# Two-layer recurrent and attention block: query and key stacks built by DRAM scratch in place of TensorE products, with new instruction orders

### What is the reference?

```python
xn = layernorm(x)                                  # x: (4, 512, 128)
s  = scan(xn)                                      # layer 0: 16 states, h = exp(dt*A)*h + dt*B*x, y = C.h + D*x
g  = silu(block(xn))                               # 16 heads of 8, causal; then 8 experts, F = 512, exact gelu, top 2
x  = x + s * g
xn = layernorm(x)
# layer 1
q, k, v = split(xn @ Wqkv.T + bqkv)                # 16 heads of 8
scores  = q.k * 8**-0.5 + pos_bias, only at listed lags
s  = (softmax(scores) @ v * sigmoid(xn @ Wgate.T + bgate)) @ Wout.T + bout
g  = silu(experts(xn))                             # 8 experts, F = 512, exact gelu, top 2
x  = x + s * g
```

### What does the change do?

The parts are written to DRAM and read back in stacked form (`part`, `stk` on SyncE's queue): six writes and twelve reads in layer 0, six writes and twelve reads for each half in layer 1 (three parts of queries and three of keys each; a part that is used in several rows is read once for each). `spread_pair`, `read_pair` and the `spread` matrices are gone. In layer 0 the projections run once over all 512 tokens. The stack has now eight rows for each head; the rows of the maxima are set to minus one on the side of the keys, and zero, later the maxima, on the side of the queries. `mparts` moves from VectorE to GpSimd and the read-out of `turn` from VectorE to ScalarE, with one identity product more in each `turn`. ScalarE's function tables are loaded at stated places (`table`, 20 of them; the profile of before has 16 loads). The load of `front` is cut in two. The bias rows (`bias`) and the first states of the recurrence stand early in the new orders. The list of TensorE holds 50 fill products at 20 places; it held 58 at 38.

```diff
 ORDER = { "SP":
-        weights:0,3 ... rest weights:0,0 weights:0,5 weights:0,1 bcw bcl:2 bcl:0 bcl:1 ...
+        x:0 x:1 front:0 front:1 rows bias:0 rest part:0,0,1,0 part:0,0,1,1 part:0,0,0,0 part:0,0,0,1 part:0,0,1,2
+        stk:0,0,1,0 stk:0,0,1,1 part:0,0,0,2 stk:0,0,0,0 stk:0,0,1,2 stk:0,0,0,1 bcw stk:0,0,0,2 bcl:0 bcl:1 bcl:2
+        bias:6 weights:0,0 ... weights:0,7 bias:7,0 bias:7,1 bias:7,2 bias:7,3 bcl:3 ...
 "PE":
-        bvec fill:4 turnhh:0 fill:2 qk:0,0 turnhh:1 projv:0,0 fill:1 qk:0,1 projv:0,1 stack:0,0,0 stack:0,0,1 fill:2
-        ... stack:0,1,7 fill:2 max:0,0 fill:2 max:0,1 bc max:0,2 max:0,3 turn:0,0,0 delta ...
+        bvec turnhh:0 turnhh:1 projv:0,0 kproj:0 projv:0,1 qproj:0 turnx:0 fill:3 bc fill:2 delta fill:21 bias:5,0
+        bias:5,1 fill:5 max:0,0 max:0,1 fill:2 max:0,2 fill:1 max:0,3 turn:0,0,0 max:0,4 max:0,5 turn:0,0,1 fill:1
 "DVE":
+        zeros norm:0,0 norm:0,1 norm:1 bvec hh:0 hh:1 rates norm:2 projv:0,0 projv:0,1 kres:0 qk:0 bias:12 q2:0 dt
+        bias:2 bias:4 bias:5,0 bias:5,1 max:0,0 max:0,1 max:0,2 max:0,3 stB:0 max:0,4 max:0,5 stB:1 max:0,6 max:0,7
+        stB:2 scan:0 scan:1 stC:0 stC:1 max:0,8 ...
...
+                def part_out(l, a, qk, part):
+                    sync.wait_ge(((q_head, q_mid, q_last), (k_head, k_mid, k_last))[qk][part][l], a + 1)
+                    ...
+                    sync.dma_start(part_scr(l, a, qk, part), (qpart, kpart)[qk][part][:, cols])\
+                        .then_inc(part_written[qk][part], 16)
+                def stack(l, a, qk, part):
+                    ...
+                    sync.wait_ge(part_written[qk][part], 16 * (l + a + 1))
+                    dst = (queries0, keys0)[qk] if l == 0 else keys1[:, :, 1 - a, :] if qk else queries1[:, :, tile(a)]
+                    src = part_scr(l, a, qk, part).rearrange("(r t) c -> r t c", t=PAIRS)
+                    for row in (Q_PARTS, K_PARTS)[qk][part]:
+                        sync.dma_start(dst[row:P:ROWS], src).then_inc(stacked1[a] if l else stacked0, 16)
...
-                def spread_pair(l, a, t):
-                    ...
-                    for i in range(3):
-                        nc.tensor.matmul(ps[:, bank, 0:HW], spread[r, e, 1, i, :], kpart[i][r, ks], ...)
-                    for i in range(3):
-                        ins = nc.tensor.matmul(ps[:, bank, HW:HW + qs.stop - qs.start], spread[r, e, 0, i, :], ...)
...
                 def max_scores(l, f):
-                    stack_wait(pe, l, a, t)
+                    stack_wait(pe, l, a)
...
                 def turn_maxima(l, a, g):
+                    nc.tensor.matmul(ps[:, SMALL_BANK, :].rearrange("p (t c) -> p t c", t=2), ident_bf[:],
+                                     queries0[:, 2 * g:2 * g + 2, half(a)], start=True, stop=False, ...)
                     for i in range(2 * HT):
                         ins = nc.tensor.matmul(ps[:, SMALL_BANK, tile(i)], maxP[:, g % 2, i, :], ident_bf[:], ...)
...
-                def read_pair(l, a, t):
-                    act.wait_ge(stack_ps[l], PAIRS * a + t + 1)
-                    ...
+                def minus_maxima(l, a, g):
+                    act.wait_ge(small_ps, small("turn", l, a, g))
+                    nc.scalar.copy(queries0[:, 2 * g:2 * g + 2, half(a)],
+                                   ps[:, SMALL_BANK, :].rearrange("p (t c) -> p t c", t=2)).then_inc(small_free, 1)
```

More of the change, by code:

```diff
@@ L21 @@
 K_PARTS = ((0, 2, 5), (1, 4), (3,))
+ROWS = 8
+TOP_HIGH, TOP_LOW = 6, 7
+MINUS_ONES = -(1.0 + 0xBF80 / 2.0 ** 23)
+TABLES = ("exp_and_others", "natural_log_exp_and_others", "gelu_and_others")
 MIDS = 16
@@ new lines @@
+        stk:0,0,1,0 stk:0,0,1,1 part:0,0,0,2 stk:0,0,0,0 stk:0,0,1,2 stk:0,0,0,1 bcw stk:0,0,0,2 bcl:0 bcl:1 bcl:2
+        bias:6 weights:0,0 weights:0,1 weights:0,2 weights:0,3 weights:0,4 weights:0,5 weights:0,6 weights:0,7
+        bias:7,0 bias:7,1 bias:7,2 bias:7,3 bcl:3 bcl:4 bcl:5 bcl:6 bcl:7 bcl:8 bcl:9 bcl:10 bcl:11 bcl:12 bcl:13
+        bcl:14 bcl:15 weights:1,0 weights:1,1 weights:1,2 weights:1,3 weights:1,4 weights:1,5 weights:1,6 part:1,0,1,0
+        part:1,0,0,0 part:1,0,0,1 weights:1,7 part:1,0,1,2 part:1,0,1,1 part:1,0,0,2 stk:1,0,1,0 stk:1,0,0,0
@@ L41 @@
+        stk:1,0,0,1 stk:1,0,1,2 stk:1,0,1,1 part:1,1,1,0 part:1,1,0,1 part:1,1,0,2 part:1,1,1,1 part:1,1,0,0
+        part:1,1,1,2 stk:1,0,0,2 stk:1,1,1,0 stk:1,1,0,2 stk:1,1,0,0 stk:1,1,1,2 stk:1,1,1,1 stk:1,1,0,1 store:0
+        store:1
     """,
     "PE": """
-        bvec fill:4 turnhh:0 fill:2 qk:0,0 turnhh:1 projv:0,0 fill:1 qk:0,1 projv:0,1 stack:0,0,0 stack:0,0,1 fill:2
-        stack:0,0,2 stack:0,0,3 turnx:0 stack:0,0,4 stack:0,0,5 stack:0,0,6 stack:0,0,7 fill:2 stack:0,1,0
-        stack:0,1,1 fill:1 stack:0,1,2 fill:1 stack:0,1,3 fill:1 stack:0,1,4 fill:1 stack:0,1,5 fill:1 stack:0,1,6
@@ L46 @@
[L46 to L65, removed]
@@ L71 @@
[L71 to L80, removed]
@@ new lines @@
+        out:0,0,0 pv:0,1 max:0,10 fill:1 max:0,11 fill:1 unit:0,4 fill:1 unit:0,5 out:0,0,1 max:0,12 fill:1 unit:0,6
+        pv:0,2 unit:0,7 max:0,13 out:0,0,2 fill:1 max:0,14 pv:0,3 max:0,15 turn:0,1,0 max:0,16 fill:1 out:0,0,3
+        max:0,17 max:0,18 flatT:0,0 fill:2 unit:0,8 attout:0,0 unit:0,9 fill:1 unit:0,10 fill:1 unit:0,11 turn:0,1,1
+        max:0,19 pv:0,4 max:0,20 turnh:0 max:0,21 pv:0,5 max:0,22 turn:0,1,2 max:0,23 unit:0,12 out:0,1,0 fill:2
+        unit:0,13 unit:0,14 turn:0,1,3 fill:1 unit:0,15 pv:0,6 unit:0,16 unit:0,17 route:0,0 pv:0,7 unit:0,18
@@ new lines @@
+        unit:0,19 pv:0,8 unit:0,20 out:0,1,1 unit:0,21 pv:0,9 unit:0,22 wT:0 unit:0,23 pv:0,10 mm1:0,0,0 mm1:0,0,1
+        out:0,1,2 mm1:0,0,2 mm1:0,0,3 pv:0,11 b2:0 mm1:0,0,4 mm1:0,0,5 mm1:0,0,6 out:0,1,3 mm1:0,0,7 mm1:0,0,8
+        mm1:0,0,9 flatT:0,1 mm1:0,0,10 mm2:0,0,0 mm2:0,0,1 attout:0,1 mm2:0,0,2 mm2:0,0,3 mm2:0,0,4 mm1:0,0,11
+        mm1:0,0,12 mm1:0,0,13 mm1:0,0,14 mm1:0,0,15 mm1:0,0,16 mm1:0,0,17 mm1:0,0,18 turnh:1 mm1:0,0,19 mm1:0,0,20
+        route:0,1 mm1:0,0,21 mm1:0,0,22 mm1:0,0,23 mm2:0,0,5 mm1:0,0,24 mm2:0,0,6 mm2:0,0,7 mm2:0,0,8 mm2:0,0,9
@@ new lines @@
+        mm2:1,0,31 max:1,4 tp:0 mm2:1,1,0 mm2:1,1,1 mm2:1,1,2 mm2:1,1,3 mm2:1,1,4 mm2:1,1,5 tp:1 tp:2 mm2:1,1,6
+        mm2:1,1,7 mm2:1,1,8 tp:3 tp:4 pv:1,0 max:1,5 mm2:1,1,9 mm2:1,1,10 mm2:1,1,11 max:1,6 out:1,0,0 max:1,7 pv:1,1
+        mm2:1,1,12 tp:5 mm2:1,1,13 max:1,8 out:1,0,1 mm2:1,1,14 mm2:1,1,15 tp:6 pv:1,2 mm2:1,1,16 tp:7 max:1,9
+        mm2:1,1,17 mm2:1,1,18 mm2:1,1,19 tp:8 pv:1,3 max:1,10 out:1,0,2 mm2:1,1,20 max:1,11 mm2:1,1,21 mm2:1,1,22
+        mm2:1,1,23 tp:9 tp:10 max:1,12 pv:1,4 max:1,13 out:1,0,3 tp:11 tp:12 max:1,14 pv:1,5 max:1,15 flatT:1,0 tp:13
@@ L104 @@
-        stack:1,1,1 upd:1,0 stack:1,1,2 stack:1,1,3 stack:1,1,4 stack:1,1,5 stack:1,1,6 osb:1,0,1 stack:1,1,7
-        mm1:1,1,1 mm1:1,1,2 mm1:1,1,3 mm1:1,1,4 mm1:1,1,5 tp:6 mm1:1,1,6 mm1:1,1,7 exp1:7 exp1:8 osb:1,0,2 exp1:9
-        exp1:10 tp:8 osb:1,0,3 tp:10 exp1:11 exp1:12 exp1:13 osb:1,1,0 exp1:14 tp:12 exp1:15 osb:1,1,1 tp:14 upd:1,1
-        osb:1,1,2 osb:1,1,3
+        table:1 pads:0 pads:1 rates turnhh:0 turnhh:1 norm qk:0 kmid:0 turnx:0 qmid:0 bc delta bias:1 dA:0 dA:1 bias:3
+        dA:2 dA:3 turn:0,0,0 turn:0,0,1 turn:0,0,2 unit:0,0 unit:0,1 turn:0,0,3 unit:0,2 unit:0,3 osb:0,0,0 dA:4 dA:5
@@ new lines @@
+        mm1:0,1,17 mm1:0,1,18 mm1:0,1,19 mm1:0,1,20 mm1:0,1,21 mm1:0,1,22 mm1:0,1,23 mm1:0,1,24 mm1:0,1,25 mm1:0,1,26
+        sout mm1:0,1,27 mm1:0,1,28 mm1:0,1,29 mm1:0,1,30 mm1:0,1,31 turnx:1,0 qk:1,0 qmid:1,0 kmid:1,0 gate:0 upd:0,1
+        mm1:1,0,0 mm1:1,0,1 mm1:1,0,2 mm1:1,0,3 turnx:1,1 mm1:1,0,4 mm1:1,0,5 gate:1 qk:1,1 qmid:1,1 mm1:1,0,6
+        kmid:1,1 mm1:1,0,7 mm1:1,1,0 table:0 rexp:1,0 table:2 mm1:1,1,1 table:0 rexp:1,1 table:2 mm1:1,1,2 mm1:1,1,3
+        mm1:1,1,4 mm1:1,1,5 table:0 exp1:0 exp1:1 exp1:2 upd:1,0 tp:0 exp1:3 exp1:4 tp:2 tp:4 osb:1,0,0 exp1:5
@@ L108 @@
+        osb:1,0,1 exp1:6 exp1:7 tp:6 exp1:8 osb:1,0,2 tp:8 exp1:9 osb:1,0,3 exp1:10 exp1:11 tp:10 osb:1,1,0 exp1:12
+        exp1:13 tp:12 osb:1,1,1 exp1:14 exp1:15 tp:14 osb:1,1,2 table:2 mm1:1,1,6 osb:1,1,3 mm1:1,1,7 upd:1,1
     """,
     "POOL": """
-        consts norm:0 norm:1 klast:0,0 q2:0,1 residual klast:0,1 bias:1 bias:11 pads ystart unit:0,10 unit:0,11
-        stC:0 unit:0,14 unit:0,15 attout:0,0 stC:1 unit:0,18 unit:0,19 stC:2 stC:3 unit:0,22 unit:0,23 stC:4 stC:5
-        stC:6 bias:13 stC:7 stC:8 attout:0,1 stC:9 stC:10 stC:11 stC:12 stC:13 stC:14 stC:15 norm1:0 q2:1,0
@@ L113 @@
-        klast:1,0 norm1:1 q2:1,1 klast:1,1
+        consts qzero norm bias:1 bias:11 klast:0 ystart bias:13 pads residual mparts:0,0,0 mparts:0,0,1 mparts:0,0,2
+        mparts:0,0,3 stC:0 stC:1 mparts:0,1,0 stC:2 mparts:0,1,1 attout:0,0 unit:0,10 unit:0,11 mparts:0,1,2
+        mparts:0,1,3 unit:0,14 unit:0,15 unit:0,18 unit:0,19 qclear unit:0,22 unit:0,23 stC:3 stC:4 attout:0,1 stC:5
```

(85 more changed lines are left out.)

375 lines of the change are left out of this document (168 added, 207 removed).

### What does the profiler show before the change?

One profiled execution on the slowest core, in us unless ns is written; L12 is line 12 of the kernel. 1 busy time (PEld: TensorE's weight loads), 2 busy tenths in 40 slices (PEclk: granted clock), 3 DMA queues, 4 the chain that ended last, 5 costly groups with the idle time before them and its releaser, 6 DMA issues.

```text
span 233.9 us, 5022 instructions; the slowest of 8 cores (226.5 to 233.9 us)
## 1 busy us (share of the span) xinstructions
PE 212.3 (91%) x1794; PEld 151.7 (65%) x1794; DVE 163.3 (70%) x430; ACT 152.1 (65%) x291; POOL 57.9 (25%) x73
## 2 busy tenths in 40 slices
PE   0699999799999898999998989999799999999982
PEld 0276432244333444789997879998699888887861
DVE  5550006869999999989999967555686821398962
ACT  5279440965026998999997427747477767896740
POOL 5214281000001798484642224110010100000000
PEclk9999657999999999999999999999999999999996
DMA  5986500440000468686968597899940000000000
GB/s 103 261 294 189 169 32 11 134 138 0 3 0 0 66 70 181 107 157 77 147 112 169 58 185 144 158 267 311 258 167 1 3 1 3 0 3 0 3 14 11
DMA packets 13176, 23.43 MB, mean 100 GB/s; under 512 B 1440, under 2 KB 2344, under 8 KB 13152
## 3 DMA queue, kind: packets, MB, share of 16 engines
q1 hardware_dynamic: 13152, 23.11, 44.3%
HBM read 22.87 MB, written 0.24 MB: 99 GB/s over the span
## 4 chain that ended last, share of the span: by engine, by line
PE 53%; DMA 17%; DVE 12%; ACT 10%; issue 5%; SPq 1%; POOL 1%; DVEq 0%; ACTq 0%
PE ps L866 10%; DMA bias_kT<-scr 9%; DVE maxq L1371 5%; PE ps L837 5%; PE ps L841 5%; PE ps L776 5%; PE ps L753 4%; PE ps L668 4%; DMA stack_mem<-scr_bc 4%; PE ps L645 3%; PE ps L671 3%; ACT probs_all L997 3%; DMA xcur<-in_x 3%; PE ps L599 2%; PE ps L593 2%
## 5 line engine op out<-in xcount | busy, mean ns | idle before, releaser
L866 PE MATMUL ps<-w2s,mid 128*128 128x128 f32 x384 | 52.3, 281 | 0.4 <-ACT mid L1053 0.4
L866 PEld LDWEIGHTS ps<-w2s,mid 128*128 128x128 f32 x384 | 47.0, 192 | 4.6 <-issue 1.8
L1371 DVE TENSOR_REDUCE maxq<-ps 128x2 f32<-128x256 f32 (+3 forms) x32 | 24.5, 819 | 20.0 <-PE ps L708 19.9
L1053 ACT ACTIVATE mid<-ps,rest 128x256 f32<-128x256 f32 x64 | 26.9, 474 | 10.6 <-PE ps L837 10.5
L837 PE MATMUL ps<-h2T,w1s 128*128 128x256 f32 x128 | 30.2, 384 | 0.8 <-DVE bias_kT L1593 0.8
L1205 POOL TENSOR_TENSOR ssm<-ssm 128x512 f32<-128x512 f32 x16 | 23.6, 1475 | 29.5 <-DVE ssm L1470 29.4
L997 ACT ACTIVATE probs_all<-ps 128x768 f32<-128x768 f32 (+1 forms) x24 | 20.2, 882 | 12.2 <-PE ps L741 11.4
L837 PEld LDWEIGHTS ps<-h2T,w1s 128*128 128x128 f32 x128 | 23.4, 190 | 4.6 <-DVE bias_kT L1593 1.0
L1378 DVE CUSTOM_DVE_ANT_0 ssm<-ps,bias_kT 128x256 f32<-128x256 f32 (+1 forms) x32 | 16.1, 554 | 9.8 <-PE ps L715 7.3
L645 PE MATMUL ps<-ident_bf 128*128 128x512 bf16 x58 | 22.0, 441 | 0.0
L1005 ACT ACTIVATE ssm<-ssm,nmax 128x256 f32<-128x256 f32 (+1 forms) x32 | 17.4, 606 | 7.0 <-DVE nmax L1378 7.0
(11 more groups left out here) (217 smaller groups left out, 337.6 us busy)
## 6 DMA issues: line engine op xcount, KB each, us to landing
stack_mem<-scr_bc SPq DMA_DIRECT2D x16, 512.0 KB, 6.3
w1s<-in_w SPq DMA_DIRECT2D x16, 256.0 KB, 6.9
w2s<-in_w SPq DMA_DIRECT2D x16, 256.0 KB, 8.0
bias_kT<-scr SPq DMA_DIRECT2D x4, 1024.0 KB, 16.4
rest<-in_rest SPq DMA_DIRECT2D x1, 472.0 KB
front<-in_front SPq DMA_DIRECT2D x1, 309.0 KB, 4.7
bias_kT<-in_pos_biasT SPq DMA_DIRECT2D x1, 289.0 KB
xcur<-in_x SPq DMA_DIRECT2D x2, 128.0 KB, 4.2
```

Source lines behind the costliest of these rows:

```text
L866: ins = nc.tensor.matmul(ps[:, out_bank(l, a, e), tile(i)], mid[:, m + P * i:m + P * (i + 1)], w2s[:, e, ft, :], start=(ft == 0 and i == 0 ...
L1053: nc.scalar.activation(mid[:, m:m + HW], ps[:, bank, 0:HW], ACT.Gelu, bias=b1c[:, n:n + 1], scale=1.0).then_inc(mid_ready[0], 1)
L1371: ins = nc.vector.tensor_reduce(maxq[:, t // 2, t % 2, i % HT, :], ps[:, bank:bank + 2, c:c + keys_of(0, i)], AX.X, ALU.max)
```

### What were the times without the change?

| What | Before |
|---|---|
| median of the runs | 236.04 us |
| the profiled execution: span of its slowest core (core 4) | 233.9 us |
| spans of the eight cores | 226.5 to 233.9 us |
| PE busy | 212.3 us (91%), 1794 instructions |
| DVE busy | 163.3 us (70%) |
| ACT busy | 152.1 us (65%) |
| POOL busy | 57.9 us (25%) |
| DMA | 23.43 MB, mean 100 GB/s |

### What was predicted before the run?

TensorE was taken to bound the kernel over most of the span, busy 91% of it. Gains of 6.5 + 8 + 3 less 2.5 made 15 us, so 221 us, 8 times in 10 between 212 and 232.

### What happened to the run time?

Change in run time: -5.1%.

The changed kernel takes 223.31 us (median of four runs, 222.06 to 226.17) beside 234.97 us for the kernel before: ratio 0.949, 95% interval 0.939 to 0.959. It is faster by about 12 us, where 15 us were forecast from the 236.04 us known then. In a later group of runs, unedited, it had the ratio 0.947 (0.931 to 0.963). Medians are of all runs of a kernel, while ratios and means over the eight cores leave out its slow runs, in which the cores of one die took over 1% longer at a lower granted clock, or which were over 1.5% above its fastest.

A forecast was written before the change was run, and what follows sets the result against it.

The forecast's parts named there:

- layer 1: Stack building in layer 1: removing 96 small products from a TensorE without idle time gains about 8 us.
- The step on layer 0's start: Start of layer 0: stacks through DRAM, last part landing near 28 us instead of 34, about 6 to 7 us gained.
- The middle: Between layer 0's start and layer 1: VectorE loses read-out and splitting of turned maxima, early work fills its waits; 3 us gained.
- The 2.5 us to be given back: Four table loads more and a new wait for all twelve reads at once cost 2 to 3 us.
- The way to the other side: Layer 0 reads land near 40 us, delaying maxima; layer 1 trips unhidden: about 242 us; slower by over 2% given 0.08.
- The identity products: In the turns: eight added identity products are paid for by eight fills fewer, at 0.44 us each.

### Why was the prediction right in the sum and wrong in a step?

**The main cause of the gain is layer 1, as forecast.** Building layer 1's stacks took 96 small products in a stage in which TensorE has next to no idle time. From the first expert product to the end the kernel before took 138.7 us and the changed one 128.8 us (medians over the cores), and on one core TensorE's busy time in it fell from 132.13 to 123.17 us. With 96 products of the same shapes put back there, read by nobody, the kernel took 234.18 us instead of 221.5 beside it, 11.1 us more by the mean over the cores, at a clock of 1.00. With the same products in layer 0's wait it took 4.2 us more. With 64 of the 96 cut out of the kernel before, the mean over the cores fell by 4.0 us, while the slowest core did not settle it (ratio 0.989, 0.977 to 1.002).

The forecast put 8 us on these products, and the size was about right. In the kernel before they take 7.0 us from the first of each group to the next other product. In the run with the load, a set between expert products also slowed the products behind it by 0.2 us. If that held for the nine groups too, it makes 8.8 us, by my estimate. The stage's 9.9 us hold 1.2 us of bias rows' products besides, which moved ahead. The load's 11.1 us are more than was removed, as it stood in 13 places. In nine of them a single set of six stood between expert products, at 0.79 us where a set in a row of sets takes 0.50 us.

**The step on layer 0's start failed.** The forecast had the parts ready at 17 to 18 us "as before", the stacks landed at 28, and 6 to 7 us won for an earlier first product of the row maxima. In fact that first product came at 35.5 us and not 31.6 (medians), 3.9 us later than before. Its prices for the two trips were too high (6.3 and 4.2 us assumed, 2.8 and 2.5 measured for 128 KB); what it missed was the order. GpSimd's third key part now stood behind the bias rows, whose inputs land at 15.9 us, and ended at 23.1 us on one core; the rest of the twelve reads of one queue, 0.57 us each to issue, followed it, and the stacks landed at 36.6 us. The bias rows' product held TensorE too, which waited for it until 31.5 us. The orders in the diff had all that: `bias:1 bias:11 klast:0` on GpSimd, one list of issues on the queue. With the key part ahead of the bias rows the first product for the maxima came at 29.1 to 30.6 us on every core, so it is the order that made it late.

The key part itself took 2.85 us, and 1.16 us in the run that moved it ahead of the bias rows. The page "GPSIMD Engine Reference" of the Trainium skill, section "Key points", says that GpSimd "shares its SBUF interfaces with VectorE", with contention when a VectorE instruction has two SBUF inputs. The traces agree in direction at most. VectorE ran a subtraction of two SBUF operands beside the slow one, but for 0.68 us, and 1.69 us were lost; for another 1.24 us it ran a reduction with one input. No run isolated it.

**Nor did a better start pay.** With the parts first and the bias rows behind the first four maxima, the first maximum came 6 us earlier (30.0 instead of 36.2 us), yet the kernel took 223.72 us, ratio 0.953, no better than the changed one with 0.949 and 0.947. The bias rows then stood between the maxima on VectorE while the granted clock of that stage was 0.90 instead of 0.99, and the stage took 5.0 us more. From the first expert product on, the rows that the recurrence reads from DRAM took 8.5 us to land instead of 5.2 on one core (medians of 16), VectorE waited 12.3 us for them on that core instead of 4.9, and the stage took 3.1 us more by the median over the cores. The forecast counted an earlier first maximum as whole gain at the end, which this run contradicts. What made those transfers slower stays open.

**The middle was underrated.** The forecast gave 3 us for VectorE's relief. From the first maximum to the first expert product the span fell by 7.6 us. VectorE's work in that stage fell from 52.2 to 38.4 us on one core: 5.9 us of read-outs and 3.0 us of splitting went to other engines, and work of the recurrence that needs no maxima had moved ahead of them. VectorE was busy 9.77 us of the 10 from 50 to 60 us before, so its work counted there. But this share is argued and not shown, as no run put the pieces back. TensorE, busy 9.47 of those 10 us, lost 6.9 us of work in the stage as well (53.1 to 46.2 us), most of it 20 identity products that the new order has elsewhere or not at all, and two table loads of ScalarE left it. Part of it is a swap: the early work fills the very wait that grew by 3.9 us.

**The 2.5 us to be given back** for four more table loads and the wait for all twelve reads did not show as such. All but one of the 20 loads now stand behind the first expert product, where TensorE idles 5.5 us and not 6.3; the wait for the reads is part of the 3.9 us. No run isolates either.

**What came out.** Forecast: 6.5 + 8 + 3 - 2.5 = 15. By stages: -3.9 + 9.9 + 7.6, which is 13.6, and 12.6 by the median of the whole spans, 12 by the ratio. That the total fits is in part luck: a step with the wrong sign, 10 us off, was covered by the middle, which gave 4.6 us more than forecast, by the last stage with 1.9 us more, and by the 2.5 us that nothing took. The way to the other side, twelve reads queueing until 40 us, came half true (landed at about 36.5 us), but not its second half: in layer 1 the trips hide behind expert products, and TensorE waits for no stack there.

**The identity products** were forecast to cancel out, eight fewer against eight new ones in the turns; no run tested that by itself. Without any of the 50 the kernel took 224.19 us, ratio 0.952, with a mean clock of 0.938: the stage up to the first expert product took 3.7 us more and the start 1.7 us less than in the changed kernel on another chip. On a third chip it took 228.75 us with further dips of the clock. What they are worth is open.

### What carries over to other kernels?

Price removed work by the stage it stands in: find a stretch where the engine has no idle time and count only that; the same 96 products cost 11 us there and 4 us in a stretch with an 8 us wait. Count also in how many places they stand: a set of six cost 0.79 us alone between large products and 0.50 us in a row of sets. When a chain moves to DMA, walk through every engine's new order up to the last input of the last transfer, and count the issues of the queue, before the transfers are priced. An earlier start of a stage is worth what the next full engine lets through, so look at the stages behind it as well: 6 us earlier gave nothing here.
